# Narrow full attention with the operand stacks of head pairs 2 to 7 laid by transfers through DRAM

**Trace summary.** The page is one execution under the profiler, slowest core; times in us unless marked ns, Lnnn a source line. Parts: engine busy times, 40 slices in busy tenths (PEclk is TensorE's granted clock), DMA queues, the critical chain, the costliest instruction groups (busy, mean ns, idle before and its releaser), DMA issues. The chain is left out here.

```text
span 435.1 us, 6669 instructions; the slowest of 8 cores (433.9 to 435.1 us)
## 1 busy us (share of the span) xinstructions
PE 375.6 (86%) x2312; PEld 215.6 (50%) x2312; DVE 255.6 (59%) x780; ACT 225.9 (52%) x472; POOL 71.7 (16%) x85
## 2 busy tenths in 40 slices
PE   4899999789987879877759999964999999887994
PEld 2354555434563441122134767662456556536794
DVE  5886785336855688895044242436676766255554
ACT  2587889148845335668725433401675766013521
POOL 7000000250033000000028980005000000023001
PEclk9999999899989997999996999995999999999999
DMA  3430000067800000000006000001810000000000
GB/s 60 92 28 1 2 2 2 0 176 154 253 3 1 0 3 1 3 3 3 0 0 194 0 2 0 2 0 41 241 46 1 2 2 0 2 0 2 0 2 12
DMA packets 26267, 14.48 MB, mean 33 GB/s; under 512 B 10925, under 2 KB 24314, under 8 KB 26234
## 3 DMA queue, kind: packets, MB, share of 16 engines
q1 hardware_dynamic: 25802, 13.86, 13.0%
q10 hardware_dynamic: 432, 0.20, 0.2%
HBM read 13.79 MB, written 0.13 MB: 32 GB/s over the span
## 5 line engine op out<-in xcount | busy, mean ns | idle before, releaser
L1374 DVE TENSOR_REDUCE c_NM<-ps_s 128x1 f32<-128x512 f32 x64 | 40.7, 683 | 6.2 <-PE ps_s L1192 6.1
L618 DVE CUSTOM_DVE_ANT_0 a_PR<-ps_s,a_TAB 128x128 f32<-128x128 f32 (+1 forms) x64 | 28.8, 487 | 11.6 <-PE ps_s L476 11.1
L555 ACT ACTIVATE a_PR<-a_PR,a_NM 128x128 f32<-128x128 f32 (+1 forms) x64 | 31.6, 555 | 2.2 <-DVE a_NM L624 2.2
L2287 PEld LDWEIGHTS ps_t<-expert_weights,f_HT 128*128 128x128 f32 x256 | 29.7, 192 | 3.3 <-issue 3.3
L2346 DVE SCALAR_TENSOR_TENSOR X<-ps_t,GATE,X 128x128 f32<-128x128 f32 x32 | 9.0, 344 | 37.0 <-PE ps_t L2287 37.0
L2322 ACT ACTIVATE f_HT<-ps_s,small_L_ffn_b 128x512 f32<-128x512 f32 x26 | 18.0, 691 | 23.5 <-PE ps_s L2261 23.5
L2287 PE MATMUL ps_t<-expert_weights,f_HT 128*128 128x128 f32 x256 | 29.7, 275 | 0.0
L2399 POOL TENSOR_SCALAR BH<-DIST 128x640 f32<-128x640 f32 x16 | 29.2, 1837 | 0.7
L1313 ACT ACTIVATE c_PT<-ps_t 128x512 f32<-128x512 f32 x42 | 23.9, 602 | 7.4 <-PE ps_t L1210 5.5
L2261 PE MATMUL ps_s<-XT,expert_weights 128*128 128x512 f32 x52 | 26.9, 652 | 0.0
L491 PE MATMUL ps_t<-ident,a_PR 128*128 128x128 f32 x160 | 25.4, 282 | 1.3 <-DVE a_PT L609 0.4
(11 more groups left out here) (418 smaller groups left out, 762.5 us busy)
## 6 DMA issues: line engine op xcount, KB each, us to landing
expert_weights<-in_L_ffn_w SPq DMA_DIRECT2D x16, 256.0 KB, 6.7
expert_weights<-in_L_ffn_w SPq DMA_DIRECT2D x24, 128.0 KB, 3.3
small_L_ffn_b<-in_L_ffn_b SPq DMA_DIRECT2D x1, 512.0 KB, 5.7
e_Wk<-in_L_xattn_Wk SPq DMA_DIRECT2D x1, 512.0 KB, 4.5
e_Wv<-in_L_xattn_Wv SPq DMA_DIRECT2D x1, 512.0 KB, 5.8
e_Wq<-in_L_xattn_Wq SPq DMA_DIRECT2D x1, 512.0 KB, 7.3
e_Wo<-in_L_xattn_Wo SPq DMA_DIRECT2D x1, 512.0 KB, 8.0
d_Wq<-in_L_attn_Wq SPq DMA_DIRECT2D x1, 512.0 KB, 5.5
```

The lines of the kernel that those rows point to most:

```text
L555: nc.scalar.activation(PR[:, n % (LEAD + 1), qt, 0:k], PR[:, n % (LEAD + 1), qt, 0:k], ACT.Exp, bias=NM[:, n % (LEAD + 1), qt:qt + 1]).the ...
L618: rel.inc(nc.vector.tensor_tensor_reduce(out=PR[:, n % (LEAD + 1), qt, 0:k], in0=c.ps_s[:, qt, 0:k], in1=TAB[:, QT * P - k:], scale=1.0, s ...
L1374: nc.vector.tensor_reduce(NM[:, u % 2, j, qt:qt + 1], MBANKS[m % 3], AX.X, ALU.max, negate=True).then_inc(s_max, 1)
L2287: mm = nc.tensor.matmul(c.ps_t[:, e % 2, q * P:(q + 1) * P], HT[:, e % 2, ch, q * P:(q + 1) * P], w.W2[:, e, ch, :], start=(ch == 0), stop ...
```

**Old kernel.**

| what | value |
|---|---|
| time, median of 3 | 441.24 us (440.83 to 442.27) |
| profiled execution: its own time, span of the slowest core | 436.83 us, 435.1 us |
| spans of the 8 cores | 433.9 to 435.1 us |
| busy share of the span: TensorE, VectorE, ScalarE, GpSimd | 86%, 59%, 52%, 16% |
| 140 to 150 us: TensorE, VectorE, ScalarE busy | 8.79, 6.34, 2.99 us |
| 150 to 164.5 us: TensorE, VectorE, ScalarE busy | 11.70, 12.53, 4.80 us |
| 164.5 to 175 us: TensorE, VectorE, ScalarE busy, granted clock | 8.73, 8.48, 6.60 us, 0.82 |
| 175 to 185 us: TensorE, VectorE, ScalarE busy | 9.07, 8.44, 6.46 us |
| 185 to 199 us: TensorE, VectorE, ScalarE busy | 11.18, 13.15, 10.05 us |
| one maximum of a tile (L1374) on VectorE | 683 ns, 64 of them |
| the eight small operations of one split of maxima on VectorE | 159.53 to 160.89 us, first group |
| the three small transfers e_CP<-e_CH on SyncE: their issues, and from an issue to landing | 2.02 us, 1.9 us |

**Computes.**

```python
def attention(x, w_qkv, b_qkv, w_o, b_o):
    B, T, D = x.shape
    dh = D // N_HEADS                      # 128 // 16 = 8
    qkv = x @ w_qkv + b_qkv
    q, k, v = jnp.split(qkv, 3, axis=-1)
    ...
    scores = jnp.einsum('bqhd,bkhd->bhqk', q, k) / jnp.sqrt(jnp.float32(dh)).astype(x.dtype)
    probs = jax.nn.softmax(scores, axis=-1)
    ctx = jnp.einsum('bhqk,bkhd->bqhd', probs, v).reshape(B, T, D)
    return ctx @ w_o + b_o
h = x + attention(layer_norm(x, ln1_w, ln1_b), w_qkv, b_qkv, w_o, b_o)
```

**Change tried.** The stacks of head pairs 2 to 7 are no longer built by TensorE. SyncE stores the rows of the parts of those pairs into a DRAM scratch, once for each of the seven products for queries and keys, and loads them back with one transfer per head and stack (56 rows of 512); pairs 2 and 3 go first, pairs 4 to 7 after them. The last eight rows of each head of QS and KS come by four further transfers, from a tile of zeros and a tile with ones in three rows. The rows of maxima follow on the same engine. The shared PSUM bank then serves only the transposes, and the splitting of the maxima is moved from VectorE to GpSimd.

```diff
...
 KEY_PRODUCTS = (slice(0, 7, 3), slice(1, 7, 3), slice(2, 7, 3))
+LATE_PAIRS = (range(2, 4), range(4, PAIRS))
...
         self.NOUGHT = self.sb("NOUGHT", [P, S], BF16)
+        self.KEYTAIL = self.sb("KEYTAIL", [HROWS - MAXROW, S], BF16)
...
                 nc.gpsimd.memset(c.NOUGHT[:, :], 0.0)
+                nc.gpsimd.memset(c.KEYTAIL[:, :], 0.0).then_inc(made, 1)
                 make_line(pool)
+                pool.wait_ge(made, 3)
+                nc.gpsimd.memset(c.KEYTAIL[0:NPART, :], 1.0)
...
     return mm
+def keep_rows(sp, kept, w, part, products, pairs, src, stored):
+    rows = slice(pairs[0] * 2 * HD8, (pairs[-1] + 1) * 2 * HD8)
+    for product in range(PRODUCTS)[products[part]]:
+        sp.dma_start(kept[w, product, rows, :], src[rows, part, :]).then_inc(stored, 16)
+def lay_rows(sp, kept, w, dst, pairs, laid):
+    for u in pairs:
+        for head in range(2):
+            at = (2 * u + head) * HD8
+            sp.dma_start(dst[head * HROWS:head * HROWS + MAXROW, u, :], kept[w, :, at:at + HD8, :]).then_inc(laid, 16)
+def lay_last_rows(sp, dst, src, laid):
+    for head in range(2):
+        sp.dma_start(dst[head * HROWS + MAXROW:(head + 1) * HROWS, 2:, :],
+                     src[0:HROWS - MAXROW, :].rearrange("p (a s) -> p a s", a=1).broadcast_to(
+                         [HROWS - MAXROW, PAIRS - 2, S])).then_inc(laid, 16)
+def lay_stacks(c, sp, kept, QS, KS, PARTS, KEY_TAIL, ready, stored, laid, tails):
+    lay_last_rows(sp, QS, c.NOUGHT, tails)
+    lay_last_rows(sp, KS, KEY_TAIL, tails)
+    for r, pairs in enumerate(LATE_PAIRS):
+        for part in range(NPART):
+            for w, products in enumerate((QUERY_PRODUCTS, KEY_PRODUCTS)):
+                if r == 0:
+                    ready(part, w)
+                keep_rows(sp, kept, w, part, products, pairs, PARTS[:, w], stored)
+        sp.wait_ge(stored, 16 * 2 * PRODUCTS * (r + 1))
+        for w, stack in enumerate((QS, KS)):
+            lay_rows(sp, kept, w, stack, pairs, laid[r])
+def wait_stacks(engine, laid, tails, r):
+    engine.wait_ge(laid[r], 16 * 2 * 2 * len(LATE_PAIRS[r]))
+    engine.wait_ge(tails, 16 * 4)
...
-def narrow_full_attention(c, tag, weights, operands):
+def narrow_full_attention(c, tag, weights, operands, kept):
...
          s_nt, s_nm, s_row, s_st, s_exp, s_pv, s_ct, s_ctt, s_rden, s_ctx, s_t1, s_c1, s_o, s_xb, s_fq, s_tile, s_inner, s_stat,
-         s_stats, s_rstd, s_n, s_t2) = (
+         s_stats, s_rstd, s_n, s_t2, s_stored, s_laid1, s_laid2, s_tails) = (
             c.sem(f"{tag}_{n}") for n in
...
              "msplit", "nt", "nm", "row", "st", "exp", "pv", "ct", "ctt", "rden", "ctx", "t1", "c1", "o", "xb", "fq", "tile",
-             "inner", "stat", "stats", "rstd", "n", "t2"))
+             "inner", "stat", "stats", "rstd", "n", "t2", "stored", "laid1", "laid2", "tails"))
         w_all = 16 * NarrowWeights.LOADS
...
-            order = [(w, u) for u in (2, 3) for w in "qk"] + [("n", 0)]
+            order = [("n", 0)]
             for t in range(GROUPS):
-                for u in (2 * t + 4, 2 * t + 5):
-                    if u < PAIRS:
-                        order += [("q", u), ("k", u)]
                 if t:
...
         user_before = shared_uses()
+        laid = (s_laid1, s_laid2)
...
                 kind, n = user_before[use]
-                emptied = {"q": s_qout, "k": s_kout, "n": s_nm, "t": s_ctx}[kind]
+                emptied = {"n": s_nm, "t": s_ctx}[kind]
                 pe.wait_ge(emptied, n + 1)
...
             def _(sp):
+                def ready(part, w):
+                    if part < 2:
+                        sp.wait_ge(s_part, 2 * part + w + 1)
+                    else:
+                        sp.wait_ge(s_less, 2 + w + 1)
+                lay_stacks(c, sp, kept, QS, KS, PARTS, c.KEYTAIL, ready, s_stored, laid, s_tails)
                 operands.lay_parts(sp)
...
                     sp.wait_ge(s_nm, t + 1)
+                    if t == 1:
+                        sp.wait_ge(s_tails, 16 * 4)
                     for e in range(2):
...
                 sp.wait_ge(s_row, rows_all * GROUPS)
+                for r in range(2):
+                    wait_stacks(sp, laid, s_tails, r)
                 operands.wait_parts(sp)
...
                     weights.BO[:, :].rearrange("p (a d) -> p a d", a=1).broadcast_to([P, QT, P]), ALU.add).then_inc(s_xb, 1)
+                msplit = Chain(s_msplit)
+                for u in range(GROUPS):
+                    nm = NM[:, u % 2, :, :]
+                    pool.wait_ge(s_max, TILES * (u + 1))
+                    if u >= 2:
+                        pool.wait_ge(s_nt, u - 1)
+                    for i in range(NPART):
+                        msplit.inc(nc.gpsimd.tensor_copy(NMB[:, i, :, :], nm))
+                        msplit.wait(pool)
+                        msplit.inc(nc.gpsimd.tensor_copy(NMS[:, u % 2, :, i, :, :],
+                                                         NMB[:, i, :, :].rearrange("p (w e) q -> p e w q", e=2)))
+                        if i < NPART - 1:
+                            msplit.inc(nc.gpsimd.tensor_tensor(nm, nm, NMB[:, i, :, :], ALU.subtract))
+                            msplit.wait(pool)
                 pool.wait_ge(s_tile, QT)
...
                 def queries(u):
-                    if u >= 2:
-                        shared_bank_free(pe, ("q", u))
-                    replicate(c, parts[0], c.SELQ, u, FIRST_Q[u] if u < 2 else c.ps_f[:, :]).then_inc(s_q, 1)
+                    replicate(c, parts[0], c.SELQ, u, FIRST_Q[u]).then_inc(s_q, 1)
                 def keys(u):
-                    if u >= 2:
-                        shared_bank_free(pe, ("k", u))
-                    replicate(c, parts[1], c.SELK, u, FIRST_K[u] if u < 2 else c.ps_f[:, :]).then_inc(s_k, 1)
+                    replicate(c, parts[1], c.SELK, u, FIRST_K[u]).then_inc(s_k, 1)
...
                     qt, j = divmod(i, GH)
-                    if i < GH:
-                        pe.wait_ge(s_qout, 2 * u + j // 2 + 1)
-                        pe.wait_ge(s_kout, 2 * u + j // 2 + 1)
+                    if u == 0 and i < GH:
+                        pe.wait_ge(s_qout, j // 2 + 1)
+                        pe.wait_ge(s_kout, j // 2 + 1)
+                    elif u in (1, 2) and i == 0:
+                        wait_stacks(pe, laid, s_tails, u - 1)
                     if m >= 3:
...
                         pe.wait_ge(s_vout, 1)
-                    if m in (4, 6):
-                        queries(m // 2)
-                    if m in (5, 7):
-                        keys(m // 2)
                     score(m)
...
                         value_products(m // GH - 1)
-                    if i in (0, 3) and t + 2 < GROUPS:
-                        queries(2 * t + 4 + i // 3)
-                    if i in (2, 5) and t + 2 < GROUPS:
-                        keys(2 * t + 4 + i // 5)
                     if i == 7 and t:
...
                     act.wait_ge(s_q, u + 1)
-                    nc.scalar.activation(QS[:, u, :], FIRST_Q[u] if u < 2 else c.ps_f[:, :], ACT.Copy).then_inc(s_qout, 1)
+                    nc.scalar.activation(QS[:, u, :], FIRST_Q[u], ACT.Copy).then_inc(s_qout, 1)
...
                 queries_out(1)
-                queries_out(2)
-                operands.on_scalar(act, 4)
-                operands.on_scalar(act, 5)
-                queries_out(3)
-                for step in range(6, operands.STEPS):
+                for step in range(operands.EARLY, operands.STEPS):
                     operands.on_scalar(act, step)
...
                     exp(m)
-                    if i in (0, 3) and t + 2 < GROUPS:
-                        queries_out(2 * t + 4 + i // 3)
                     if i == 5 and t:
...
             def _(dve):
-                stat, done, msplit = Chain(s_stat), Chain(s_n), Chain(s_msplit)
+                stat, done = Chain(s_stat), Chain(s_n)
...
                     dve.wait_ge(s_k, u + 1)
-                    nc.vector.tensor_scalar(KS[:, u, :], FIRST_K[u] if u < 2 else c.ps_f[:, :], c.MAXCOL[:, :], None,
+                    nc.vector.tensor_scalar(KS[:, u, :], FIRST_K[u], c.MAXCOL[:, :], None,
                                             ALU.add).then_inc(s_kout, 1)
...
                                             negate=True).then_inc(s_max, 1)
-                    if i == TILES - 1:
-                        split_maxima(u)
-                def split_maxima(u):
-                    nm = NM[:, u % 2, :, :]
-                    dve.wait_ge(s_max, TILES * (u + 1))
-                    if u >= 2:
-                        dve.wait_ge(s_nt, u - 1)
-                    for i in range(NPART):
-                        msplit.inc(nc.vector.tensor_copy(NMB[:, i, :, :], nm))
-                        msplit.wait(dve)
-                        msplit.inc(nc.vector.tensor_copy(NMS[:, u % 2, :, i, :, :],
```

(12 more changed lines are left out.)

**Predicted.** SyncE's issues were taken as the new limit of the changed stage. 4.9 - 3.8 - 0.8 + 1.5 + 0.7 = 2.5 us slower gave 443.7 us, range 439.2 to 450.

**After the run.** The kernel now needs 1.8% more time.

| what | before | after |
|---|---|---|
| time, median (range) | 441.62 us (440.83 to 442.27) | 449.61 us (448.74 to 449.87) |
| ratio after to before, 95% interval | | 1.0178 (1.0155 to 1.0201) |
| profiled execution: its own time, span of core 1 | 436.83 us, 435.1 us | 449.58 us, 445.4 us |
| core 1: first operand part (ScalarE) starts | 135.2 us | 135.5 us |
| core 1: first score by key | 164.6 us | 179.0 us |

The kernel became 8.0 us slower. The changed stage has grown by 7.3 us on it (core 0: 94.0 to 101.7, core 7: 93.9 to 101.2). The profiled execution of before happened to be 4.8 us under its kernel's median, so the two spans differ by more (10.3 us) than the two medians.

The account below looks back on a forecast made before the run.

Parts of the forecast that it names:

- two waits of about 2.1 us: On SyncE, each batch of loads waits for its stores to land; a small transfer took 1.9 us to land.
- if the issues cost 0.6 us each: SyncE's transfers priced like the small ones: the loop starts some 7 us later still, kernel at about 450 us.
- 4.9 us: Later start of the loop over scores by key, near 169.5 instead of 164.6, behind SyncE's 52 stack transfers.
- 3.8 us for the replications: Loop steps without replication: 5.1 us saved over 22 steps, about 1.3 of it put down to the clock.
- 0.8 for the split: Maxima split leaves VectorE: an estimated 0.8 us gained.
- the prediction's own counter-case: Loop at VectorE's pace, 0.68 us a step for 40 steps: saves 6.9 us, ends at 439.2; faster by over 0.3%: 0.20.
- the charge for GpSimd: Slower split chain on GpSimd holds the transposes of maxima up, perhaps 0.5 us three times: 1.5 us lost.
- the charge of 0.7 us for the clock: Lower clock after the wait for rows of maxima, expected again and longer: 0.7 us lost.

**Why the prediction had the direction and missed the size.**

**What was right.** The change was expected to delay the start of the loop over scores by key, since SyncE issues the first rows of maxima behind 52 transfers for the stacks. The main cause of the 8.0 us is the time that SyncE takes to issue that batch: the rows are ready at 158.99 us and are issued at 176.17, TensorE stands 17.1 us for them, and the changed stage grows from 94.1 to 101.5 us. With no transfers of stacks at all the stage took 85.9 us. With the rows of maxima issued by ScalarE, and the batch left on SyncE, it took 96.5: the order is worth 5.0 us, and most of the rest stays because the loop then stands 9 us at its step 8 for the last stacks, which the same issues hold back.

**The step that failed: the time of an issue.** The prediction priced each of the 52 issues at 0.47 us: "136 + 52 x 0.47 = 160.4, plus two waits of about 2.1 us" put the end of the last issue of a stack at 164.6. It ended at 174.24, 9.6 us later. The price of 0.47 us was the spacing of plain loads of small weights. The term measured:

- the 24 loads took 6.15 and 12.15 us, 0.76 us each: 18.3 us instead of 11.3, 7.0 us more
- the 28 stores took 7.23 and 8.66 us, 0.57 us each on average: 15.9 instead of 13.2, 2.7 us more (the issue of a store of 32 rows mostly took 0.42 us, that of one of 64 rows 0.58)
- four transfers of constants were left out of the sum and kept SyncE until 137.3: 1.3 us more
- the two waits for stores took 1.2 and 1.5 us: 1.5 us less

Together 9.5 us of the 9.6. The kernel before had the warning in it: its rows of maxima and its small operand parts cost 0.70 and 0.60 us an issue (median), more than the 0.43 of the weights. They were mentioned for another case ("if the issues cost 0.6 us each"), and that case, near 450 us, is the one that came in total, inside the range given but not its forecast. It is partly luck that the total fits: in that case the prediction's loop starts at about 176.5 us (169.5 and some 7) and saves 2.4, and measured are 179.0 and 6.8. The reason for the 0.71 us of a load is its source: the rows of one head lie in the scratch as seven runs of eight rows. With the scratch laid out so that each load reads one block of 56 rows, with the same rows and bytes, a load's issue took 0.42 us; the stores of 32 rows rose from 0.42 to 0.58, and the stage took 98.0 us on the core read, 3.4 less.

**What the loop saves, sized too low.** The forecast had 3.8 us for the replications and 0.8 for the split, less 1.5 and 0.7 us for GpSimd and the clock, 2.4 us. The loop took 51.6 us before (164.6 to 216.2) and 44.8 after (179.0 to 223.8): 6.8 us saved, all in its first 40 steps, which run at 0.685 us each, the time of one maximum on VectorE (683 ns). That is the pace of the prediction's own counter-case (6.9 us); it was right about the loop and wrong about the end, since the start slipped by 14.4 and not by 4.9 us. Neither the charge for GpSimd (0.5 us three times for its slower chain) nor the gain of 0.8 us on VectorE appears in the time: with the split back on VectorE the stage took 101.3 us against 101.5. Nor does the charge of 0.7 us for the clock. The low clock is there: 0.50 while TensorE stands, 0.67 in the first 10 us of the loop, where the kernel before had 0.81. But the first 40 steps take 27.4 us here and 27.4 us in the kernel without transfers of stacks, whose loop had no such wait ahead of it and 0.77 in its first 10 us. Filling 11.4 us of the wait with matmuls left the kernel at 451.01 us where the changed kernel beside it took 451.23. A loop begun at full clock was not run, so what that would save stays open. The Trainium skill (TensorE: Matmul & The Clock Gate, Part 1) has half rate, 1.2 GHz, as the state of an idle TensorE; the 0.50 in the wait agrees.

**What was left out.** In the setup one added fill on GpSimd stands ahead of what a transfer waits for, and it is issued at 6.14 us instead of 5.59. That these 0.55 us reach the end is likely but not shown: the changed stage begins 0.3 us later on core 1 and 0.6 us later by the median of the cores.

**The sum as measured, on core 1.** The loop starts 14.4 us later, of which 0.3 us stood before the stage, and 6.8 us come back inside it, so the next stage begins 7.6 us later. By the medians of the eight cores it begins 8.0 us later. The kernel took 8.0 us more, and 7.6 us more in a later pair of measurements (443.62 and 451.23 us). The forecast had 4.9 and 2.4, which is 2.5 us net: two terms that were each too small by much (9.5 and 4.4 us), with the larger error in the first. The two errors partly cancel, and this is what kept the result inside the range. What stays open is the stage behind the changed one, 2.4 us longer on core 1 in the profile after than in that of before (72.15 to 74.54 us from the first loads of one stage to those of the next). The changed kernel had both 72.7 and 74.6 us for it, on two cores of one later execution, so I don't count it as an effect of the change.

**What to carry to other kernels.**

Where transfers replace work of an engine, price the issue and not the bytes: count the transfers on the engine that issues them, take the time of one from the row with the same kind of pattern, and ask which small, urgent transfer comes behind them in that engine's order. Here 40 us of issues and waits for stacks and constants stood in front of 1.6 us of rows of maxima, which waited 17 us for them. Ask also when the batch itself is needed: with the rows of maxima on another engine the loop still stood 9 us for the last stacks, and the stage stayed 2.4 us above that of the kernel before. A kernel with the feared transfers left out tells early what the idea can give at most (here 8.2 us of the stage), and so how much issue time it may cost.

**What the runs showed of the hardware.**

- The time of an issue on SyncE changed with the pattern: a load of 56 rows of 1 KB from seven runs took 0.712 us, of the same rows from one block 0.421 us. A store to the scratch took mostly 0.42 us for 32 rows and 0.58 us for 64; with the target split by head it took 0.58 and 0.59 us.
- Stores of 32 and 64 KB to DRAM landed 1.6 to 2.3 us after their issue, and the loads that read them back were issued 1.2 and 1.5 us after the last store's issue had ended.
- The idle wait of 17 us had a granted clock of 0.50, that is 1.2 GHz, and the 10 us behind it 0.67.
- On one chip the four experiments traced there had granted clocks of 0.77 to 0.82 on most cores over long parts of the stages behind the changed one. The kernel before, not traced there, took 459.79 us at mean clocks of about 0.90 on most cores, against 441.62 us in the first measurement and 443.62 on another chip. The changed stage still agreed between cores where no such clock fell into it: 101.2 to 101.9 us over the eight cores with the split back on VectorE.
